# The neighbour block of row block 0 moved behind the next batch's maxima, with the adjacency transposes in later strip portions

### Which function is being tuned?

```python
d2 = sq[:, :, None] + sq[:, None, :] - 2.0 * jnp.einsum('bdn,bdm->bnm', xyz, xyz)
_, idx = jax.lax.top_k(-d2, k)          # k = 8, 512 features
...
for i in range(NUM_BLOCKS):             # 4
    shortcut = points
    p = _lrelu(points)
    g = _group_point(p, idx_t)
    c = jnp.einsum('oi,bin->bon', w_center[i], p)
    gn = jnp.einsum('oi,bikn->bokn', w_neighbor[i], g)
    points = (c + gn.sum(axis=2)) / (K + 1.0) + shortcut
```

### What was edited?

Row block 0 becomes the last of the four (`NEAR_ORDER`), and for every batch but the last VectorE makes it after the next batch's maxima and the first `lre`. `stack_tail` now stands in front of the first `u_lo`, and the queries' diagonal form behind it. The strip portions are cut into eleven; the first u comes after portion 1, the two halves of the transposes after portions 2 and 3, the first r after portion 4.

```diff
-        n_parts = 2 * BLOCKS + 1
-        parts = [[] for _ in range(n_parts)]
+        SHARES = (4, 4, 2, 2, 2) + (4,) * (2 * BLOCKS - 2)
+        parts = [[] for _ in SHARES]
         for j, (k, i) in enumerate(work):
-            parts[(sum(cost[:j]) * 2 + cost[j]) * n_parts // (2 * sum(cost))].append((k, i))
+            middle = (sum(cost[:j]) * 2 + cost[j]) * sum(SHARES)
+            parts[sum(middle >= 2 * sum(cost) * sum(SHARES[:m + 1]) for m in range(len(SHARES)))].append((k, i))
+        GRAPH_U = {1: 0, 5: 1, 7: 2, 9: 3}
+        GRAPH_R = {4: 0, 6: 1, 8: 2, 10: 3}
+        ADJACENCY = {2: 0, 3: 1}
...
-        NEAR_ORDER = (2, 1, 0, 3)
+        NEAR_ORDER = (2, 1, 3, 0)
...
 # VectorE, tile_maxima; near_difference and near_marks are the old loop's body
                 if not first:
                     graph_start(b - 1)
-                    query_leads_diag(b)
+                    near_difference(b - 1, KC - 1)
+                    near_marks(b - 1, KC - 1)
+                    stack_tail(b)
                 for k in range(BLOCKS):
                     if not first:
                         graph_lo(b - 1, k)
                     if k == 0 and not first:
-                        stack_tail(b)
+                        query_leads_diag(b)
...
 # VectorE, neighbours
-                for at, i in enumerate(NEAR_ORDER):
+                for at in range(KC if last else KC - 1):
...
 # TensorE, before the scores
-                        pe.wait_ge(near_ready, b * KC)
+                        pe.wait_ge(near_ready, b * KC - 1)
...
 # TensorE, strips; ScalarE's copies follow the same order
-                        if j == 0:
-                            continue
-                        if j == 1:
-
+                        if j in GRAPH_U:
                             pe.wait_ge(max_done, (before + n) * NG)
-                            adjacency(b - 1, 0)
-                        (graph_u, graph_r)[(j - 1) % 2](b - 1, (j - 1) // 2)
-                        if j == 1:
-                            adjacency(b - 1, 1)
+                            graph_u(b - 1, GRAPH_U[j])
+                        if j in ADJACENCY:
+                            adjacency(b - 1, ADJACENCY[j])
+                        if j in GRAPH_R:
+                            graph_r(b - 1, GRAPH_R[j])
```

More of the change, by code:

```diff
@@ L647, in body @@
                                 strip_out(b, k)
-                        if j == 1:
-                            adjacency(b - 1, 0)
-                        if j % 2 == 1:
-                            graph(b - 1, j // 2)
-                        if j == 1:
-                            adjacency(b - 1, 1)
+                        if j in ADJACENCY:
+                            adjacency(b - 1, ADJACENCY[j])
+                        if j in GRAPH_U:
+                            graph(b - 1, GRAPH_U[j])
                 sc.wait_ge(sq_done, b + 1)
@@ L840, in _, with near_difference, near_marks @@
             query_rests_diag(0)
+            def near_difference(b, at):
+                i = NEAR_ORDER[at]
+                lower = i * P
+                if i:
+                    v.wait_ge(mirror_done, b * 2 + (1 if i == 2 else 2))
+                    g, o = MIRROR_HOME[i]
+                    v.tensor_tensor(near[:, 0:lower], psG[g][:, o:o + lower], sq_half[:, 0:lower], ALU.subtract)
+                v.wait_ge(strip_ready, b * KC + i + 1)
+                v.tensor_tensor(near[:, lower:D], strips[i][:], sq_half[:, lower:D], ALU.subtract).then_inc(near_ready, 1)
+            def near_marks(b, at):
+                i = NEAR_ORDER[at]
+                v.wait_ge(near_ready, b * KC + at + 1)
+                carried(v)
+                v.max(near8[:], near[:]).then_inc(near8_ready, 1)
+                v.wait_ge(near8_ready, b * KC + at + 1)
+                carried(v)
+                v.match_replace(marked[:], near8[:], near[:], TAKEN).then_inc(marked_ready, 1)
+                v.wait_ge(marked_ready, b * KC + at + 1)
+                v.scalar_tensor_tensor(adj[:, i, :], marked[:], TAKEN, ident_wide[:, D - P - i * P:2 * D - P - i * P],
+                                       ALU.is_equal, ALU.add).then_inc(adj_ready, 1)
             def tile_maxima(b, tiles, first, last):
@@ L913, in neighbours @@
                 v.wait_ge(sq_ready, b + 1)
-                for at, i in enumerate(NEAR_ORDER):
-                    lower = i * P
+                for at in range(KC if last else KC - 1):
                     if at == RESULT_AT and not last:
@@ L919, in neighbours @@
                         tiles = tiles_of(v, b + 1)
[L920 to L925, removed]
+                    near_difference(b, at)
                     if at == RESULT_AT and not last:
                         result_rests()
[L928 to L937, removed]
+                    near_marks(b, at)
                 if last:
```

### What does the profiler show before the change?

One profiled execution on the slowest core, in us unless ns is written; L12 is line 12 of the kernel. 1 busy time (PEld: TensorE's weight loads), 2 busy tenths in 40 slices (PEclk: granted clock), 3 DMA queues, 4 the chain that ended last, 5 costly groups with the idle time before them and its releaser, 6 DMA issues.

```text
span 568.0 us, 14794 instructions
## 1 busy us (share of the span) xinstructions
PE 521.9 (92%) x5384; PEld 382.0 (67%) x5385; DVE 400.0 (70%) x851; ACT 237.6 (42%) x445; POOL 218.1 (38%) x297
## 2 busy tenths in 40 slices
PE   5698889999999999999999999999999998999866
PEld 1487766667678677666776677667766777767555
DVE  4757765966877754498589858985898589655644
ACT  3346447312755216742174217421742175313521
POOL 7000127624661011764276427642764276101000
PEclk9799979999999999999999999999999999999969
DMA  8940003030303000303040304030303030000000
GB/s 257 343 128 2 1 2 109 31 112 16 110 29 111 0 0 14 108 29 111 0 122 29 111 0 122 29 111 0 122 29 111 0 122 16 1 1 14 2 0 15
DMA packets 18659, 35.08 MB, mean 62 GB/s; under 512 B 1660, under 2 KB 1760, under 8 KB 18636
## 3 DMA queue, kind: packets, MB, share of 16 engines
q1 hardware_dynamic: 18636, 34.78, 19.0%
HBM read 33.14 MB, written 1.64 MB: 61 GB/s over the span
## 4 chain that ended last, share of the span: by engine, by line
PE 65%; DVE 18%; issue 11%; DVEq 2%; DMA 1%; SPq 1%; POOL 1%; ACT 1%; POOLq 0%; ACTq 0%
PE psK L1079 11%; PE psS L1079 10%; PE psB L1060 9%; PE psA L1048 5%; PE psS L1286 4%; DVE tile_max L854 4%; DVE q_max L808 4%; PE psK L1298 3%; PE psK L1191 3%; PE psK L1200 2%; PE psS L1290 2%; DVE marked L933 2%; PE psA L1252 1%; PE psA L1286 1%; PE psS L1221 1%
## 5 line engine op out<-in xcount | busy, mean ns | idle before, releaser
L438 POOL TENSOR_TENSOR ctx_lo<-ctx,ctx_hi 128x256 f16<-128x256 f32 x168 | 127.3, 793 | 28.5 <-ACT ctx_hi L533 28.5
L494 POOL TENSOR_TENSOR diag<-strip,ident_half 128x128 f32<-128x128 f32 x32 | 17.8, 562 | 149.6 <-ACT strip L558 149.6
L566 ACT ACTIVATE u_hi<-psA 128x400 f16<-128x400 f32 x28 | 14.1, 504 | 95.8 <-PE psA L1048 95.7
L1079 PE MATMUL psK<-ctx_hi 128*128 128x256 f16 (+1 forms) x165 | 53.2, 322 | 0.2
L1079 PE MATMUL psK<-ctx_hi,ctx_lo 128*128 128x256 f16 (+1 forms) x165 | 53.2, 322 | 0.0
L1079 PE MATMUL psK<-ctx_lo,ctx_hi 128*128 128x256 f16 (+1 forms) x165 | 53.1, 322 | 0.0
L792 DVE TENSOR_TENSOR u_lo<-psA,u_hi 128x400 f16<-128x400 f32 x28 | 16.1, 575 | 47.3 <-ACT u_hi L566 47.3
L663 ACT ACTIVATE probs<-psS,mask_cur 128x400 f32<-128x400 f32 x72 | 40.0, 595 | 12.6 <-PE psS L1290 12.6
L1079 PE MATMUL psS<-ctx_hi 128*128 128x128 f16 (+1 forms) x176 | 44.1, 274 | 0.0
L1079 PE MATMUL psS<-ctx_lo,ctx_hi 128*128 128x128 f16 (+1 forms) x176 | 43.9, 273 | 0.0
L1079 PE MATMUL psS<-ctx_hi,ctx_lo 128*128 128x128 f16 (+1 forms) x176 | 43.8, 272 | 0.0
(11 more groups left out here) (290 smaller groups left out, 1357.3 us busy)
## 6 DMA issues: line engine op xcount, KB each, us to landing
ctx<-in_ctx SPq DMA_DIRECT2D x23, 768.0 KB, 4.7
ctx<-in_ctx SPq DMA_DIRECT2D x7, 512.0 KB
xq<-in_x SPq DMA_DIRECT2D x8, 200.0 KB
xr<-in_x SPq DMA_DIRECT2D x8, 200.0 KB
out<-pts SPq DMA_DIRECT2D x8, 200.0 KB
ctx<-in_ctx SPq DMA_DIRECT2D x21, 72.0 KB
k_stash<-in_L_xattn_Wq SPq DMA_DIRECT2D x1, 1024.0 KB, 8.9
k_stash<-in_L_xattn_Wk SPq DMA_DIRECT2D x1, 1024.0 KB, 11.2
```

The source lines that it names most:

```text
L438: piece = pool.tensor_tensor(ctx_lo[0:rows, i + t, cols], landing(c, o)[0:rows, t, cols], ctx_hi[0:rows, i + t, cols], ALU.subtract)
L494: pool.tensor_tensor(diag[:, i * P:i * P + P], strips[i][:, 0:P], ident_half[:], ALU.mult).then_inc(diag_ready, 1)
L1079: last = nc.tensor.matmul(strip_banks[k % 2][:, 0:D - k * P], left[:, c, k * P:k * P + P], right[:, c, k * P:D], start=i + j == 0, stop=False)
```

### How fast was the old version?

| | us |
|---|---|
| median of 3 runs | 569.44 |
| lowest, highest | 568.96, 571.96 |
| profiled execution, own time | 569.8 |
| its span | 568.0 |
| busy: PE (TensorE) | 521.9 (92%) |
| busy: DVE (VectorE) | 400.0 (70%) |
| busy: ACT (ScalarE) | 237.6 (42%) |
| busy: POOL (GpSimd) | 218.1 (38%) |
| mean granted TensorE clock | 0.976 of full |

### Faster or slower?

The edit cost 1.2% of the run time.

| | before | after |
|---|---|---|
| median, us | 570.70 (4 runs) | 577.58 (4 runs) |
| lowest, highest | 568.96, 571.96 | 575.73, 577.78 |
| ratio, 95% interval | | 1.0115 (1.0075 to 1.0156) |
| profiled execution, own time, span | 569.8, 568.0 | 575.73, 573.9 |
| busy PE, DVE, us | 521.9, 400.0 | 521.0, 397.6 |

The kernel became 6.9 us slower by the medians, 1.2%. TensorE and VectorE are busy for no longer than before, so it is waiting. TensorE's list of waits after the change, for the whole span: what was waited for, us in total, times, longest. The list of before has neither of the first two lines.

A forecast was written before the change was run, and what follows sets the result against it. VectorE was taken as the limit between batches, TensorE from the first strip portion on; new waits of 2.3 to 3.1 us against 0.9 won, about 1.6 us at seven boundaries, add 11 us: 580.5 us, range 570 to 586.

The forecast's parts named there:

- The block leaves a chain that is only 0.9 us longer than ScalarE's beside it: Between batches, before q_max: q_two from ScalarE comes at 412.48, q_max starts at 413.36, so maxima gain at most 0.9 us.
- TensorE waits 1.3 us for `lre`: At the first u: after 18 strip matmuls and no transposes TensorE waits 1.3 us for `lre`, against 0.3 before.
- TensorE waits 0.8 to 1.6 us for adj: At the first transposes: TensorE arrives at 428.9, adj from VectorE's late block at 429.7 to 430.5.
- 3.0, up to 3.9: VectorE's time in us for the late block behind `lre`: about 3.0, up to 3.9 if GpSimd slows it.
- The second transposes and `u_lo` add 0.5: In the strips: second transposes against ScalarE's copies, and u_lo now behind stack_tail, add about 0.5 us.
- 1.4 to 2.2 us lost per boundary, 1.0 where a batch has two tiles, 11 us in all: New waits of 2.3 to 3.1 us against 0.9 won per boundary; seven boundaries at about 1.6 us.
- The strongest way to the other side, a block that fits into VectorE's slack: Late block does not hold TensorE; 0.9 us or somewhat more kept seven times, about 562 us; chance of faster 0.1.

### Why the prediction came out as it did

The main cause, first. Between the first Gram strip and the first r TensorE is the limit, and the new order makes it stand there for VectorE. At a boundary between two batches of one tile each, at full granted clock, the time from one batch's first query matmul to the next one's went from 57.02 to 58.37 us: 0.71 us won in front of the strips (16.26 against 16.97), 2.06 lost from the first strip to the last r (32.55 against 30.49). The order alone makes 1.35 of the 2.06: with it, and VectorE's block left in its old place, that stretch took 31.84 us, and with the late block cut to 8 columns 31.85. Its largest part is the wait at the first u: only 18 strip matmuls and no transposes are left in front of it, and TensorE stands 1.35 us for `lre`, the graph's first input (7.5 us over seven boundaries, in the list of waits). The moved block, with its wait for adj, the block's result (2.8 us over seven boundaries), makes the other 0.71, and that is just what its move wins in front. The medians went from 570.70 to 577.58 us, ratio 1.0115 (1.0075 to 1.0156).

- **The block leaves a chain that is only 0.9 us longer than ScalarE's beside it.** Right. After the change VectorE stands 2.0 us in front of q_max and waits for q_two, its input from ScalarE, and the first strip comes 0.71 us sooner after the first query matmul; q_max itself took 3.11 us where it had taken 2.92. With the block cut to 8 columns in the kernel before, the boundary became 0.43 us shorter, not the 2.7 that the block takes.
- **TensorE waits 1.3 us for `lre`.** Right: 1.35 us. But the step taken from it afterwards, that filling this wait would give the time back, was wrong. With two more chunks in front of u the wait was gone and the kernel took 577.52 us, as the changed one does. TensorE now waited 0.72 us for tail_right, VectorE's operand for a strip's last chunk, still for adj, and at a later `lre`.
- **TensorE waits 0.8 to 1.6 us for adj.** Mis-sized, and of the terms of the sum this is the one that was furthest off. It waited 0.42 us by the profile (0.58 between the matmuls, 434.71 to 435.29). The block took 2.9 us, the low end of "3.0, up to 3.9": `lre` was slow beside GpSimd (1.20 us against 0.69), but the block's subtract (0.68) and compare (0.75) were not. TensorE came to the transposes 7.66 us after the first strip matmul, where 7.5 was reckoned.
- **The second transposes and `u_lo` add 0.5.** Near: the transposes started 0.13 and 0.18 us late, and r stood 0.07 us for `u_lo`.
- **1.4 to 2.2 us lost per boundary, 1.0 where a batch has two tiles, 11 us in all.** Measured 1.35, just below the low end, and 1.03 in the one whose batch has three tiles (88.34 us against 87.31). In that one and in the last, whose batch has two, `lre` took 0.69 us, and the waits were 0.56 and 0.47 for `lre` and 0.36 for adj. Five boundaries of the one kind and two of the other would make 8.8 us, an estimate; the sum had 11, chiefly by the wait for adj. The medians differ by 6.9 and the profiled executions by 5.9, and what is between these and 8.8 was in no term of the sum. From the first query matmul of the first boundary to that of the last, six boundaries, the traces differ by 7.8 us. Outside them the changed kernel is ahead, each time at a higher granted clock: by 0.95 us before the first boundary (0.96 against 0.92), by 0.34 in the last up to its last r (57.32 us at 1.00 against 57.66 at 0.97) and by 0.6 behind that (0.93 against 0.89). In the last boundary before the change the clock was 0.77 of full from 478.97 to 486.50 us; in front of it TensorE had waited four times 0.15 to 0.17 us for a tile's maxima and once 0.36. Whether the change brings the higher clock is not shown. The total came out in its range, and the sign was right; the boundaries alone, 570.7 + 8.8, would have come nearer to the forecast 580.5 than the measured 577.6.
- **The strongest way to the other side, a block that fits into VectorE's slack.** Not so: VectorE had been busy 8.06 of the 8.66 us between first strip and first r, and was busy 11.16 of 11.47 after. With the block moved and the transposes left at their place the kernel took 596.98 us (one run), waiting 3.6 us for adj, so the later transposes do hide most of the block, and not all.

What stays open: with the late block cut and more strip in front of u the kernel is back at the time of before (570.96 us, ratio 1.0009), but its boundary is not: 57.40 us against 57.02. It has the gain of 0.69 us in front of the strips and takes 31.56 us against 30.49 in them. By the start times of TensorE's matmuls it stands there 0.41 us at tail_right, 0.31 at the second pair of transposes and 0.44 at a later `lre` (0.22 before). The kernel's time is level all the same because the last boundary differs: 25.81 us to its first strip at a granted clock of 1.00, where the kernel before took 27.61 at 0.94. No portion layout was tried that keeps the tail chunk behind r and the later portions whole.

The Trainium skill, "Perfetto Trace Analysis", Optimization Strategy, says to find the gaps on the most contended engine of a regime and then to make what they depend on start sooner or end faster. The traces agree that the loss is in such gaps of TensorE. They also show that filling one of them is not enough: the 1.35 us gap was filled, and the stretch stayed at 32.6 us.

### What carries over to other kernels?

Before moving work off one engine's chain, find the second-latest input of what it held up: here q_two was ready only 0.9 us before q_max started behind the block, so a block of 2.7 us could pay no more than that. When an order is rearranged for one late result, check each wait passed on the way; taking the transposes from in front of u opened a gap before the block mattered at all. And a wait that is filled with work taken from later is won only if the engine that is waited for has slack behind it. Last, price a change in one stretch at the same granted clock as well as in the whole time: here two kernels were 4 us apart by their ratios and 0.04 us apart in the boundary that tells them apart.

### What did the runs show of the hardware?

Beside GpSimd, a VectorE subtract and compare of 8 columns took 0.63 and 0.71 us. In the kernel before with the block cut, where they lie at another place and GpSimd stands idle, the same two took 0.17 us each, while MAX8 of 8 columns took 0.17 in one and 0.16 in the other. Each of the slow ones ended within 0.03 us of the end of a GpSimd instruction or group, as GpSimd's timeline of the kernel with the cut late block and more strip shows:

```profile
426.53 3.00 POOL L442 TENSOR_TENSOR ctx_lo<-ctx,ctx_hi 128x256 f16<-128x256 f32 x4
429.50 1.26 POOL L490 TENSOR_TENSOR xr<-xr,bo_rows 100x512 f32<-100x512 f32 x1
```

The first ends at 429.53 (the subtract at 429.56), the second at 430.76 (the compare at 430.77). The Trainium skill, "SBUF — State Buffer", SBUF: two separate sides, has a port pair that a VectorE instruction with two SBUF inputs and a GpSimd instruction that reads SBUF hold one at a time for their whole length. These rows agree; MAX8, with one input, is not held up. The whole block's subtract, 0.68 us beside GpSimd, shows no such wait, so how much a given instruction pays depends on where it falls.

With the block moved and the first transposes left in front of u, TensorE stood 3.6 us for adj, until 451.12 us. From 453.21 on, seven strip matmuls in a row started 0.43 us apart instead of 0.22. The granted clock from 453.0 to 456.5 us was 0.57 in the mean, that is the lower level of 1.2 GHz for most of it. In the changed kernel, with waits of 1.35 and 0.42 us at the same boundary, the granted clock was 1.00 throughout.
